# Layer 0's last unit and closing steps: statistics, biases, turns and a norm at other places

## The diff under test

The offsets of a row tile become: sum 2, statistics 3 (a function of their own, `row_stat`), power 4, centre 5, final 6, high part 7, low part 8, turn 10, copy 11; for T = 4 they are 1, 1, 3, 3, 6, 6, 7, 12, 13. The biases of rows 1 to 3 are added in slots 7, 12 and 18. The last row tile's turn and the second part of the last output's turn write into the two halves of the bank pair `p_max` and count on semaphores of their own. In step U+1 the low part of the output's first 384 columns is made in slot 4. GpSimd's norm of group 1 of the last unit stands in slot 18 of step U.

```diff
@@ -511,13 +511,14 @@
                         (last, 11): (1, 0), (last, 13): (1, 1), (last, 17): (1, 2), (last, 21): (1, 3)}
         self.next_lo = {(last - 2, 19): (0, 0), (last - 2, 20): (0, 1), (last - 1, 19): (0, 2), (last - 1, 20): (0, 3),
                         (last, 12): (1, 0), (last, 14): (1, 1), (last, 18): (1, 2), (last, 22): (1, 3)}
-        self.row_bias = [3, 8, 13, 20]
+        self.row_bias = [3, 7, 12, 18]
         self.row_base = [3, 9, 15, 21, 42]
         self.last_acc = {16: 0, 17: 1, 18: 2, 19: 3}
         self.last_bias_t = 17
-        self.last_row = {2: 1, 3: 2, 4: 6, 5: 6}
+        self.last_row = {2: 1, 3: 1, 4: 3, 5: 3, 6: 6, 7: 6, 8: 7, 10: 12, 11: 13}
         self.row_place = [4, 9, 13, 17, 18]
-        self.row_acc, self.row_sum, self.row_pow, self.row_centre, self.row_final, self.row_hi, self.row_lo, self.row_turn = 0, 2, 3, 3, 4, 5, 7, 9
+        self.row_acc, self.row_sum, self.row_stat, self.row_pow, self.row_centre = 0, 2, 3, 4, 5
+        self.row_final, self.row_hi, self.row_lo, self.row_turn, self.row_copy = 6, 7, 8, 10, 11
         self.shared_lo = {(last, g, t) for g in (2, 3) for t in (1, 3, 5)} if layer == 0 else set()
         self.units = B if layer == 0 else 2 * B
         self.per = self.units // B
@@ -540,13 +541,13 @@
                 uses.append(("ctx", self.ctx[j]))
             if outs and j == self.out_t - 2 and layer0_end:
                 uses.append(("out", 0))
-            if outs and j == self.out_t:
-                uses.append(("out", 1 if layer0_end else 0))
+            if outs and j == self.out_t and not layer0_end:
+                uses.append(("out", 0))
             if t == MAX_T and (scores if g < self.groups - 1 else proj):
                 uses.append(("max", g))
             if outs and not prep:
                 T = self.row_tile(self.units - 1 if proj else self.units if scores else self.units + 1, j, self.row_turn)
-                if T is not None:
+                if T is not None and T < EARLY - 1:
                     uses.append(("row", T))
         return uses
 
@@ -694,6 +695,7 @@
         misc32 = sc.ps("misc", [P, 512])
         p_query = p_proj if layer == 0 else p_sc
         misc16 = misc32[:].bitcast(F16)
+        last16 = [p_max[:, i, :].bitcast(F16) for i in range(2)]
 
         padded, onehot_made, onehot_seeded = (sc.sem(n) for n in ("padded", "onehot_made", "onehot_seeded"))
         onehot_placed = [sc.sem(f"onehot_placed{i}") for i in range(2)]
@@ -723,6 +725,8 @@
                  "bo_loaded", "g2_loaded", "b2_loaded", "b1_loaded", "mid_biased", "mid_stats_made",
                  "mid_mv_made", "mid_var_made", "mid_rstd_made", "mid_centred", "mid_normed", "mid_hi_made",
                  "mid_lo_made"))
+            last_row_turned, last_row_copied, last_out_turned, last_out_copied = (sc.sem(n) for n in (
+                "last_row_turned", "last_row_copied", "last_out_turned", "last_out_copied"))
         if layer == 1:
             res_d, out_d, gain_d, shift_d, last_eps = closing
             at_row = lambda i, n: ctx_room[i][:, 2 * E * n:2 * E * (n + 1)].bitcast(F32)
@@ -1187,12 +1191,13 @@
             def out_transposes(s, part=0, ks=range(ET)):
 
                 pe.wait_ge(o_lo_made, s - 1 + part)
-                misc_wait(s, ("out", part))
+                if part == 0:
+                    misc_wait(s, ("out", 0))
                 for a in range(2):
                     for k in ks:
                         o = (a * ET + k) * P
-                        last = pe.transpose(misc16[:, o:o + SQ], oparts[:SQ, a, k * P:(k + 1) * P], ident16[:SQ, :SQ])
-                last.then_inc(misc_ready, 1)
+                        last = pe.transpose((misc16, last16[1])[part][:, o:o + SQ], oparts[:SQ, a, k * P:(k + 1) * P], ident16[:SQ, :SQ])
+                last.then_inc(last_out_turned if part else misc_ready, 1)
 
             def row_products(T, ks=range(ET)):
 
@@ -1216,12 +1221,13 @@
 
                 r = RROWS[T]
                 pe.wait_ge(mid_lo_made, T + 1)
-                misc_wait(s, ("row", T))
+                if T < EARLY - 1:
+                    misc_wait(s, ("row", T))
                 for a in range(2):
                     for k in range(ET):
                         o = (a * ET + k) * P
-                        last = pe.transpose(misc16[:, o:o + r], cparts[:r, T % 2, a, k * P:(k + 1) * P], ident16[:r, :r])
-                last.then_inc(misc_ready, 1)
+                        last = pe.transpose((misc16 if T < EARLY - 1 else last16[0])[:, o:o + r], cparts[:r, T % 2, a, k * P:(k + 1) * P], ident16[:r, :r])
+                last.then_inc(misc_ready if T < EARLY - 1 else last_row_turned, 1)
 
             def close_rows(T, half):
 
@@ -1526,9 +1532,13 @@
 
             def row_copy(T):
                 r0, r = ROW0[T], RROWS[T]
-                act.wait_ge(misc_ready, sl.misc_count(U - 1 + (sl.row_base[T] + sl.row_turn) // NSLOT, ("row", T)))
-                act.copy(outT[0][:, :, :, r0:r0 + r],
-                         misc16.rearrange("p (a k s) -> p a k s", a=2, k=ET)[:, :, :, :r]).then_inc(misc_freed, 1)
+                if T < EARLY - 1:
+                    act.wait_ge(misc_ready, sl.misc_count(U - 1 + (sl.row_base[T] + sl.row_turn) // NSLOT, ("row", T)))
+                else:
+                    act.wait_ge(last_row_turned, 1)
+                src = misc16 if T < EARLY - 1 else last16[0]
+                act.copy(outT[0][:, :, :, r0:r0 + r], src.rearrange("p (a k s) -> p a k s", a=2, k=ET)[:, :, :, :r]
+                         ).then_inc(misc_freed if T < EARLY - 1 else last_row_copied, 1)
 
             def step(s, par, b, cpar, kind):
                 prep, proj, has_scores, outs = kind
@@ -1561,8 +1571,8 @@
                         if i == 1:
                             act.wait_ge(proj_ready, NPROJ * (U - 2) + 8)
                         act.activation(next_weights[i][1][:, k], next_w32[i][:, k], ACT.Identity, scale=WS).then_inc(next_hi_made, 1)
-                    if sl.row_tile(s, j, sl.row_turn + 1) is not None:
-                        row_copy(sl.row_tile(s, j, sl.row_turn + 1))
+                    if sl.row_tile(s, j, sl.row_copy) is not None:
+                        row_copy(sl.row_tile(s, j, sl.row_copy))
                     if sl.row_tile(s, j, sl.row_hi) is not None:
                         row_hi(sl.row_tile(s, j, sl.row_hi))
                     if proj:
@@ -1771,9 +1781,12 @@
 
             def last_out_copy(part):
                 ks = (slice(0, ET - 1), slice(ET - 1, ET))[part]
-                dve.wait_ge(misc_ready, sl.misc_count(U + 1, ("out", part)))
-                src = misc16.rearrange("p (a k s) -> p a k s", a=2, k=ET)[:, :, ks, :SQ]
-                dve.tensor_copy(outT[0][:, :, ks, (B - 1) * SQ:], src).then_inc(misc_freed, 1)
+                if part == 0:
+                    dve.wait_ge(misc_ready, sl.misc_count(U + 1, ("out", 0)))
+                else:
+                    dve.wait_ge(last_out_turned, 1)
+                src = (misc16, last16[1])[part].rearrange("p (a k s) -> p a k s", a=2, k=ET)[:, :, ks, :SQ]
+                dve.tensor_copy(outT[0][:, :, ks, (B - 1) * SQ:], src).then_inc((misc_freed, last_out_copied)[part], 1)
 
             def out_copy(s, par, b):
 
@@ -1792,6 +1805,9 @@
                 dve.wait_ge(proj_ready, row_use(T) + 1)
                 dve.wait_ge(mid_biased, T + 1)
                 dve.scalar_tensor_tensor(mid[T][:r], p_proj[:r, row_use(T) % 2, :], 1.0 / WS, mid[T][:r], ALU.mult, ALU.add).then_inc(proj_freed, 1)
+
+            def row_stat(T):
+                r = RROWS[T]
                 dve.wait_ge(proj_freed, row_use(T) + 1)
                 dve.bn_stats(stats[:r, T % 2, :], mid[T][:r]).then_inc(mid_stats_made, 1)
                 dve.wait_ge(mid_stats_made, T + 1)
@@ -1872,7 +1888,7 @@
                     if layer == 0 and proj and j in sl.k_lo:
                         k_lo(s, sl.k_lo[j])
                     if layer == 0 and s == U + 1:
-                        if j == 6:
+                        if j == 4:
                             last_out_lo(0)
                         if j == 7:
                             last_normalise()
@@ -1917,8 +1933,12 @@
                         row_final(sl.row_tile(s, j, sl.row_final))
                     if sl.row_tile(s, j, sl.row_lo) is not None:
                         row_lo(sl.row_tile(s, j, sl.row_lo))
+                    if sl.row_tile(s, j, sl.row_stat) not in (None, EARLY - 1):
+                        row_stat(sl.row_tile(s, j, sl.row_stat))
                     if sl.row_tile(s, j, sl.row_sum) is not None:
                         row_sum(sl.row_tile(s, j, sl.row_sum))
+                    if sl.row_tile(s, j, sl.row_stat) == EARLY - 1:
+                        row_stat(EARLY - 1)
                     if s == U and sl.close.get(j - 1, (0, 0))[1] == 1:
                         T = sl.close[j - 1][0]
                         if 1 <= T < 4:
@@ -2135,7 +2155,7 @@
```

(2 more changed lines are left out.)

## What the kernel has to compute

```python
# x: (8, 100, 512), ctx_1024: (8, 722, 512); 16 heads of 32
kn = _layer_norm(key, ln1_g, ln1_b)      # also query, value
Q, K, V = qn @ wq + bq, kn @ wk + bk, vn @ wv + bv
attn = softmax(Q K^T / sqrt(32))
out = (attn V).reshape(B, Sq, E) @ wo + bo
x = residual + out
y = _layer_norm(x, ln2_g, ln2_b)
y = gelu(y @ w1 + b1) @ w2 + b2
return x + y
```

## Baseline

| what | before |
|---|---|
| median of 3 runs | 1459.75 us |
| the profiled execution: time / span | 1459.83 us / 1458.1 us |
| TensorE busy (share of span) | 1376.1 us (94%) |
| VectorE busy | 877.7 us (60%) |
| ScalarE busy | 685.7 us (47%) |
| GpSimd busy | 452.4 us (31%) |
| mean granted TensorE clock | 0.983 |
| last instruction of layer 0's attention, first matmul of the MLP | 527.94 us, 529.86 us |

### Its profile

The page is one execution under the profiler, slowest core; times in us unless marked ns, Lnnn a source line. Parts: engine busy times, 40 slices in busy tenths (PEclk is TensorE's granted clock), DMA queues, the critical chain, the costliest instruction groups (busy, mean ns, idle before and its releaser), DMA issues.

```text
span 1458.1 us, 31567 instructions
## 1 busy us (share of the span) xinstructions
PE 1376.1 (94%) x12865; PEld 875.9 (60%) x12865; DVE 877.7 (60%) x1576; ACT 685.7 (47%) x1322; POOL 452.4 (31%) x493
## 2 busy tenths in 40 slices
PE   6989999999998779999999999999999999999997
PEld 4556666666664545444556666666666666666665
DVE  6768778878877758434435454455554455545565
ACT  3547666766754645221224444444444444444432
POOL 3125566666665731200001111112111111121123
PEclk9999999999999889999999999999999999999999
DMA  8226443444443044132333334123333321423321
GB/s 260 66 62 169 124 128 83 131 122 140 109 134 97 9 152 133 58 109 104 123 80 70 103 70 111 41 51 101 71 103 71 92 60 40 112 65 97 96 72 39
DMA packets 117533, 140.56 MB, mean 96 GB/s; under 512 B 49789, under 2 KB 91789, under 8 KB 115341
## 3 DMA queue, kind: packets, MB, share of 16 engines
q1 hardware_dynamic: 116201, 136.28, 34.4%
q10 hardware_dynamic: 1188, 2.27, 0.5%
HBM read 63.15 MB, written 21.35 MB: 58 GB/s over the span
## 4 chain that ended last, share of the span: by engine, by line
PE 47%; DVE 3%; issue 1%; ACT 1%; POOL 0%; POOLq 0%; ACTq 0%; DVEq 0%
PE attn_p_proj L1101 17%; PE attn_p_proj L1096 14%; PE attn_p_max L1123 3%; PE attn_p_sc L1318 2%; PE attn_p_sc L1154 2%; PE attn_p_sc L1153 2%; PE attn_p_pv L1182 1%; PE attn_p_proj L1245 1%; PE attn_p_pv L1181 1%; PE attn_p_pv L1183 1%; DVE attn_nmax L1696 1%; PE attn_p_max L1245 1%; DVE attn_knat L1729 1%; ACT attn_probs L1464 1%; ACT attn_knat L1493 0%
## 5 line engine op out<-in xcount | busy, mean ns | idle before, releaser
L807 POOL TENSOR_TENSOR attn_probs<-kernel_w_first,attn_probs 128x400 f16<-128x400 f32 x96 | 90.6, 944 | 674.3 <-ACT attn_probs L1464 674.3
L1696 DVE TENSOR_REDUCE attn_nmax<-attn_p_max 100x1 f32<-100x722 f32 x250 | 226.0, 904 | 118.9 <-PE attn_p_max L1123 116.4
L1101 PE MATMUL attn_p_proj<-kv_w_v,attn_ctxT 128*128 128x512 f16 (+1 forms) x1152 | 264.3, 379 | 0.0
L1454 ACT ACTIVATE kernel_w_first<-attn_p_sc,attn_score_bias 128x400 f32<-128x400 f32 x192 | 113.5, 591 | 307.9 <-PE attn_p_sc L1154 307.9
L1096 PE MATMUL attn_p_proj<-attn_ctxT,kv_w_k 128*128 128x361 f16 x1536 | 249.1, 317 | 4.1 <-DVE attn_knat L1729 3.5
L807 POOL TENSOR_TENSOR attn_probs<-attn_p,attn_probs 128x400 f16<-128x400 f32 x186 | 202.6, 1094 | 155.4 <-ACT attn_probs L1464 149.9
L1096 PEld LDWEIGHTS attn_p_proj<-attn_ctxT,kv_w_k 128*128 128x128 f16 x1536 | 144.6, 97 | 88.6 <-DVE attn_knat L1729 9.7
L1101 PEld LDWEIGHTS attn_p_proj<-kv_w_v,attn_ctxT 128*128 128x128 f16 (+1 forms) x1152 | 110.4, 101 | 111.0
L1454 ACT ACTIVATE attn_p<-attn_p_sc 128x400 f32<-128x400 f32 x192 | 96.2, 501 | 147.2 <-PE attn_p_sc L1150 143.2
L1101 PE MATMUL attn_p_proj<-l_w_v,attn_ctxT 128*128 128x512 f16 (+1 forms) x576 | 133.4, 382 | 1.0 <-DVE attn_vbuf L1735 0.9
L1096 PE MATMUL attn_p_proj<-attn_ctxT,kernel_w_first 128*128 128x361 f16 x768 | 129.2, 319 | 0.0
(11 more groups left out here) (259 smaller groups left out, 2589.3 us busy)
## 6 DMA issues: line engine op xcount, KB each, us to landing
kv_w<-attn_knat SPq DMA_DIRECT2D x128, 180.5 KB, 3.5
attn_kstack<-attn_knat SPq DMA_DIRECT2D x192, 90.2 KB, 2.2
ctx_turned<-attn_ctxT SPq DMA_DIRECT2D x8, 1444.0 KB, 8.1
attn_ctxT<-ctx_turned SPq DMA_DIRECT2D x8, 1444.0 KB, 8.7
attn_kstack_b<-attn_knat SPq DMA_DIRECT2D x64, 180.5 KB, 3.6
attn_c<-in_ctx_dram SPq DMA_DIRECT2D x35, 256.0 KB, 3.7
kv_w_v<-in_L_xattn_w_dram SPq DMA_DIRECT2D x7, 1024.0 KB, 5.5
q_parts<-attn_probs SPq DMA_DIRECT2D x16, 200.0 KB, 2.4
```

Source lines behind the costliest of these rows:

```text
L807: eng.tensor_tensor(probs[:r, g % 2, 1, t, :HG * SQ], p32[:r, t % 3, :], probs[:r, g % 2, 0, t, :HG * SQ], ALU.subtract).then_inc(p_lo_mad ...
L1101: last = pe.matmul(bank[:r, :], ctxT[:, cpar, ca, k, P * t:P * t + r], w_v[:, wa, k, c0:c0 + E], **flags)
L1454: act.activation(p32[:r, t % 3, :], p_sc[:r, t % 2, :HG * SQ], ACT.Exp, bias=bias_col[:r, 0:1] if score_bias else 0.0).then_inc(exp_made, 1)
L1696: dve.tensor_reduce(nmax[:SQ, hh:hh + 1], max_banks(u, g, hh)[:SQ, :, :HALF], AX.XY, ALU.max, negate=True).then_inc(max_made, 1)
```

## On the chip

The edit hardly moved the run time (-0.37%).

The change makes the kernel faster: 1454.09 us median (6 runs, 1452.99 to 1454.88) against 1459.52 us for the kernel before, measured with it (6 runs, 1457.97 to 1460.61), ratio 0.9963, 95% interval 0.995 to 0.9976. In the series of the last two experiments it was 1454.39 against 1458.37 us, ratio 0.9976 (0.9967 to 0.9986). The prediction was 1457.2 us with a range from 1455.0 to 1459.0.

The account below looks back on a forecast made before the run. It took TensorE as held by waits for VectorE, ScalarE and GpSimd, so orders decide, not busy time. Terms of -1.8, -0.7 and -0.1 made about 2.6 us: 1457.2 us, range 1455.0 to 1459.0.

Parts of the forecast that it names:

- the last unit's own step: Last unit of layer 0: TensorE nearly full, other slots of the biases give 0 to 0.3; -0.1 in the sum.
- The start of the next step: Step before the tail: statistics at 486.02 go behind the maximum TensorE awaits for 1.36 us; 0.7 us won.
- the wait of 1.44 us for row tile 2's turn: Step before the tail: the turn's wait, 1.4 us, goes when the turn comes a slot later.
- the wait for row tile 3's sum: Step before the tail: the next wait TensorE meets once row tile 2's turn is later; no size given.
- The tail: Closing steps up to the MLP: last copy of P·V, and the MLP, 1.6 to 2.0 us sooner; -1.8 in the sum.
- the parallel chain: Tail: with one of two GpSimd norms gone forward, its second part comes 2.5 us sooner, not taking back P·V's gain.
- the 0.3 us foreseen: Tail, VectorE: low part of out now precedes the last copy of P·V, costing about 0.3 where they meet.
- 2.1: Tail: last row tile's turn, in its own bank behind P·V, no longer delays that product: -2.1 us.
- the 0.3 us feared there from the moved norm: Tail: the norm among GpSimd's subtractions may lengthen the wait before the last P·V by some 0.3 us.
- The wait of 3.2 us in front of P·V: Tail: last P·V waits 3.2 us for the last low part of the probabilities; this wait stays.
- The biases: Last unit: their other slots give 0 to 0.3 us.
- The strongest way to the other side: Last group: GpSimd's and VectorE's low parts over 3 us later, TensorE idles at lower clock: about 1463 us; slower 0.04.

Follow-up runs that it names:

- the last two experiments: Changed kernel with the statistics put back directly behind their sum, 1457.64 us; and the whole change again, 1454.39 us; the kernel before took 1458.37 us.
- second trace of the changed kernel: Trace from running the whole change again, nothing else altered, against the kernel before: 1454.39 us, ratio 0.9976.

## Afterwards

### Why the prediction was right or wrong

Its direction was right, its size was not: 2.6 us forecast, 5.4 measured, 1454.09 us where 1455.0 was the lowest it allowed. In a later series the change gave 4.0 us. The failed step is the one it valued least, the last unit's own step, "nearly full" and worth 0 to 0.3 us. At equal clock that step became 4.3 to 4.4 us shorter.

**The main cause.** VectorE took the row statistics (about 1 us for each row tile) between a tile's sum and the maximum that frees a score bank for TensorE. Behind that maximum they hold up no matmul. With only this part taken back from the changed kernel, it took 1457.64 us instead of 1454.39 in the same series, so 3.25 of the 4.0 us hang on it; the last unit's step then took 52.15 us. With the row schedule alone changed that step took 49.05 us, as with the whole change. (The step is measured on TensorE, from its transposition of the maxima in slot 4 to that in slot 22.) In it TensorE waited 7.96 us before and 3.92 after. The prediction knew this mechanism and applied it once, to row tile 3 at the start of the next step, while in the last unit's step it happens for row tiles 0, 1 and 2 as well. The sign was in the trace before the change: TensorE was busy for 47.10 of 55.06 us, and of the other 7.96 us 5.8 were six waits on the maximum. Three of the six stood behind the statistics, the others behind the centring and the last step of a row tile.

**What the step gave, at equal clock.** 53.41 us with the old order, 52.15 with the later slots, 49.05 with the statistics behind as well, 49.04 with the biases moved too: -1.26, -3.10 and 0. The remaining 1.65 us of the 6.02 between the first two traces are the granted clock: one execution has 0.92 in the second group of the step and another of the same order 1.00. A second trace of the changed kernel has it as well (0.91, 18.85 for 17.16 us). So it is a matter of the execution; whether the change makes it rarer, the traces are too few to tell. That the first series gave 5.4 us and the later one 4.0 is not explained by any run.

**The start of the next step.** The forecast was that the wait of 1.44 us for row tile 2's turn goes, that TensorE then meets the wait for row tile 3's sum, and that 0.7 us stay won, as the statistics no longer stand ahead of the maximum there. Both old waits went, 1.44 and 1.21 us, but nothing stayed won: the stretch from slot 22 of the last unit's step to slot 4 of the next grew from 10.23 to 10.64 us, and to 10.48 in the second trace. The term that failed is the wait for that sum, which was named and given no price: 0.43 us before, 2.32 after, with 0.96 us of waiting for ScalarE new beside it. The sum came 0.96 us later in its stretch. Of that, VectorE sat idle for 0.56 us for ScalarE's part of the last V tile, ahead of which ScalarE now makes the high part of row tile 2 (0.62 us, two slots later than before); and the low part of that row tile took 1.11 us instead of 0.68. This is read from the traces; no run moves these pieces alone. The two groups behind took 17.46 us before, and 18.02 and 17.23 in the two traces of the changed kernel, so no loss is shown there.

**The tail.** Forecast -1.8; measured -1.12 and -1.14 between traces of the same mean clock, and only -0.48 with the second trace of the changed kernel. From the start of the last P·V to the MLP the gain is steady, 1.27 us: 9.33 to 9.35 us in four traces with the old closing steps, 8.08 or 8.09 in four with the new ones. The wait and the turn did leave P·V, 2.07 us. What failed is the step by which the parallel chain, GpSimd's norm, ScalarE's high part and VectorE's low part of the output, does not take back what P·V gains. The low part stands ahead of the copy of P·V and starts 2.88 us after P·V does, and the copy waits for it: 0.55 us in the first trace, where P·V took 2.8 us at a granted clock of 0.50, and 1.3 us in the second, where it took 2.05. Against that, the last norm no longer stands behind the low part as well, which gives back 0.25 us. In both traces VectorE's last norm starts 4.10 us after P·V, for 5.39 before. Net that is the 0.3 us foreseen where P·V ran slow, which by itself cost 0.5 us (2.8 for 2.3 us), and 1.05 us where it ran fast; either way 1.27 us are won and not 2.1. The part from the last maximum to P·V took 10.70 and 10.85 us in the first two traces, but from 10.5 to 11.8 over all, with either order; the 0.3 us feared there from the moved norm can't be read from it. The wait of 3.2 us in front of P·V stayed, as said.

**The biases.** Forecast 0 to 0.3 us. Together with the rest they give 0.01 in the step. Alone on the old order they cost: 1461.11 us against 1457.98.

**The strongest way to the other side** (GpSimd's and VectorE's low parts over 3 us later in the last group) did not come: the stretch from the last maximum to P·V went from 10.70 to 10.85 us, and to 11.49 in the second trace.

### What to carry to other kernels

Before valuing a reordering, add up the waits of the bounding engine by stage and by releaser, and look at what stands on the releasing engine between its trigger and the awaited result; 1 us of small operations there, for each of three row tiles, was worth 3.1 us, more than the tail. Work that nobody awaits soon belongs behind the operation that frees a bank. Before valuing a shorter product, look at what its reader stands behind: the copy of the last P·V stood behind another chain's result, and a P·V of 2.05 us gave no more than one of 2.8. And cut two traces at the same landmarks with the granted clock beside each stretch, as one execution's dip (1.65 us here) looks like an effect of the order.

### What the runs showed of the hardware

A VectorE operation with two SBUF inputs can take several times its length beside GpSimd work. The low part of K, 128x722, took 0.97 us in the median, 1.73 us at one place of the last unit's step, and 4.39 us at that place when only the biases had been moved; four GpSimd operations in a row, the third of them the bias, lay beside it, and it ended 0.77 us after the last of them. The Trainium skill, in "SBUF — State Buffer", section "SBUF: two separate sides", says that VectorE with two SBUF inputs and a GpSimd operation that reads SBUF take the shared ports as an exclusive lock for a whole instruction. The trace fits that, with VectorE kept out for several instructions of GpSimd; it does not show the lock itself. Before the change four GpSimd operations lay in a row at that place too, and VectorE was done 0.80 us after the start of the second. What let it in there is not shown.

The granted clock fell in the last unit's step in some executions and not in others, of the same order with the same waits: 0.58 and 0.56 in the two stretches of 2 us from 456 to 460 us of the first trace of before, against 1.00 throughout with the closing steps alone changed. TensorE had waited 1.13 and 0.72 us just before in both. It cost 1.65 us there, and 1.69 us between two traces of the changed kernel. The Trainium skill, in "TensorE: Matmul & The Clock Gate", Part 1, says that the same kernel shows different numbers of slow matmuls at its start in different runs; the traces here show such a difference in the middle of a kernel.
